# Dense attention: VectorE's order of maxima, divided outputs and a group's statistics in a slot

**Profiler page.** One profiled execution on the slowest core, in us unless ns is written; L12 is line 12 of the kernel. 1 busy time (PEld: TensorE's weight loads), 2 busy tenths in 40 slices (PEclk: granted clock), 3 DMA queues, 4 the chain that ended last, 5 costly groups with the idle time before them and its releaser, 6 DMA issues.

```text
span 1182.9 us, 35739 instructions
## 1 busy us (share of the span) xinstructions
PE 887.5 (75%) x14275; PEld 671.1 (57%) x14340; DVE 824.7 (70%) x2234; ACT 710.9 (60%) x1441; POOL 556.5 (47%) x583
## 2 busy tenths in 40 slices
PE   3687758878999664688988488988479956777683
PEld 2455547736777444255675256766268834555673
DVE  4676747888878797678877577757656757776563
ACT  5877546765655665666557476656356765765331
POOL 3474755456567345254351422221560575657334
PEclk9797759988999877799999699989679966987797
DMA  4330142231010000100001000000033221110133
GB/s 110 92 95 28 53 111 80 58 86 29 29 38 21 32 23 30 43 22 12 4 4 46 1 3 4 4 4 1 30 104 96 74 68 49 37 37 24 58 94 88
DMA packets 63040, 53.75 MB, mean 45 GB/s; under 512 B 13915, under 2 KB 51291, under 8 KB 62685
## 3 DMA queue, kind: packets, MB, share of 16 engines
q1 hardware_dynamic: 57100, 42.25, 12.6%
q0 software_dynamic: 4096, 8.40, 2.4%
q10 hardware_dynamic: 1683, 0.81, 0.3%
HBM read 34.22 MB, written 16.25 MB: 43 GB/s over the span
## 4 chain that ended last, share of the span: by engine, by line
PE 36%; DVE 29%; ACT 13%; issue 11%; POOL 6%; DMA 4%; POOLq 1%; ACTq 0%; DVEq 0%; SPq 0%
PE psum L741 12%; PE psum L1324 5%; DVE area L2039 3%; POOL sorted_in L2993 3%; PE psum L1342 2%; DVE stats L2020 2%; ACT xn L1439 2%; PE psum L883 2%; DVE negm L2180 2%; DVE area L2324 1%; DVE area L2212 1%; PE psum L748 1%; PE psum L965 1%; ACT area L1415 1%; DVE area L2363 1%
## 5 line engine op out<-in xcount | busy, mean ns | idle before, releaser
L1415 ACT ACTIVATE area<-psum 128x512 bf16<-128x512 f32 (+2 forms) x164 | 85.6, 537 | 121.2 <-PE psum L741 61.6
L2039 DVE TENSOR_TENSOR area<-psum,area 128x512 bf16<-128x512 f32 (+3 forms) x156 | 92.7, 618 | 39.8 <-ACT area L1415 38.5
L1599 ACT ACTIVATE area<-psum 77x1024 f32<-77x1024 f32 (+1 forms) x96 | 92.7, 1017 | 22.1 <-PE psum L894 14.4
L2693 DVE TENSOR_TENSOR area<-area 128x512 bf16<-128x512 f32 x106 | 74.0, 703 | 44.9 <-ACT area L1935 32.4
L2793 POOL TENSOR_TENSOR moe<-stage,moe 128x512 bf16<-128x512 f32 x47 | 54.6, 1163 | 105.9 <-ACT moe L1410 105.9
L1324 PE MATMUL psum<-xT_hi,moe 128*128 128x128 bf16 x848 | 99.1, 228 | 4.7 <-DVE xT_lo L2039 2.8
L2786 POOL TENSOR_SCALAR rstd<-moments 128x4 f32<-128x4 f32 (+1 forms) x49 | 13.5, 275 | 153.3 <-DVE moments L2024 150.2
L1324 PE MATMUL psum<-xT_lo,moe 128*128 128x128 bf16 x424 | 84.9, 228 | 0.0
L1342 PE MATMUL psum<-moe,area 128*128 x424 | 84.2, 279 | 0.3 <-DVE area L2693 0.3
L1324 PEld LDWEIGHTS psum<-xT_hi,moe 128*128 x848 | 76.9, 103 | 9.9 <-issue 6.5
L2920 POOL TENSOR_TENSOR area<-area 128x640 bf16<-128x640 f32 x64 | 79.4, 1263 | 0.0
(11 more groups left out here) (278 smaller groups left out, 3054.1 us busy)
## 6 DMA issues: line engine op xcount, KB each, us to landing
area<-sorted_in SPq DMA_DIRECT2D x22, 256.0 KB, 4.0
sorted_out<-area SPq DMA_DIRECT2D x22, 256.0 KB
stage<-in_w_L0m SPq DMA_DIRECT2D x16, 256.0 KB, 2.8
stage<-in_w_L2m SPq DMA_DIRECT2D x16, 256.0 KB, 2.7
stage<-in_w_L3m SPq DMA_DIRECT2D x16, 256.0 KB, 2.7
sorted_in<-area SPq DMA_DIRECT2D x2, 1472.0 KB, 7.4
stage<-in_w_L2a SPq DMA_DIRECT2D x8, 320.0 KB, 3.3
stage<-in_w_L1x SPq DMA_DIRECT2D x6, 320.0 KB, 3.0
```

The source lines that it names most:

```text
L1415: ins = act.activation(out, bank, ACT.Copy)
L1599: act.activation(A.PF[n % 4][0:A.L, :].rearrange("p (k n) -> p k n", k=2), K.ST[0:A.L, 2 * half:2 * half + 2, :], ACT.Exp, scale=A.scale). ...
L2039: ins = dve.tensor_tensor(out, bank, high, ALU.subtract)
L2693: dve.tensor_tensor(R.HL[u], R.HF[u], upper(R.HF[u]), ALU.subtract).then_inc(K.tile_split, tiles.one())
```

**Old kernel.**

- median of three runs: 1185.57 us (1183.19 to 1192.4)
- the profiled execution: 1184.6 us, span 1182.9 us
- VectorE (DVE) busy: 824.7 us, 70% of the span
- TensorE (PE) busy: 887.5 us, 75%
- ScalarE (ACT) busy: 710.9 us, 60%
- GpSimd (POOL) busy: 556.5 us, 47%
- chain that ended last, by engine: PE 36%, DVE 29%, ACT 13%, issue 11%, POOL 6%, DMA 4%
- on that chain: DVE statistics, line 2020: 2%
- on that chain: DVE maxima, line 2363: 1%

**Task.**

```python
x = x + _L0_xattn_ref(_layernorm(x), ctx_512, ctx_512, ...)   # "L0x"; L3x has the same form
...
def _L0_xattn_ref(q, k, v, ...):      # q, k, v projected, split into 16 heads of 8
    ...
    scores = jnp.einsum('bhqd,bhkd->bhqk', qh, kh) * scale
    attn = jax.nn.softmax(scores, axis=-1)
    out = jnp.einsum('bhqk,bhkd->bhqd', attn, vh)
    ...
    return concat @ Wo + bo
```

**Modification.** In VectorE's `dense`, the statistics of the group ahead and of the finished group move from the head of the slot to behind the first two row maxima and the divided outputs. In GpSimd's `dense`, the roots that belong to them move from the head of the slot to between the two low parts of the exponentials. No instruction is added or taken away.

```diff
@@ -2394,17 +2394,17 @@
         values(0)
         for b in range(B + 4):
             ahead = b // GB + 1
-            if A.begun <= ahead < NG and b % GB == 0:
-                g_stats(ahead)
             done = A.finished(b, 0)
-            if done is not None:
-                tokens_stats(A.then, done)
             if A.late is not None and b in (2, 3):
                 add_own(A.late, b)
             if b < B:
                 row_maxima(b, (0, 1))
             if 0 <= b - 3 < B:
                 outputs(b - 3)
+            if A.begun <= ahead < NG and b % GB == 0:
+                g_stats(ahead)
+            if done is not None:
+                tokens_stats(A.then, done)
             if b >= 4:
                 turn_outputs(b - 4)
             if b < B:
@@ -2921,17 +2921,18 @@
 
         for b in range(B + 4):
             ahead = b // GB + 1
-            if A.begun <= ahead < NG and b % GB == 0:
-                rstd(slice(0, 128), group(ahead))
-            done = A.finished(b, 0)
-            if done is not None:
-                rstd(slice(0, 128), group(done))
             if b < B and b % GB == 0:
                 late_values_lo(b // GB)
             if A.late is not None and b == 0:
                 gather(A.late, 3)
             if 0 <= b - 2 < B:
                 exponentials_lo(b - 2, 0)
+            if A.begun <= ahead < NG and b % GB == 0:
+                rstd(slice(0, 128), group(ahead))
+            done = A.finished(b, 0)
+            if done is not None:
+                rstd(slice(0, 128), group(done))
+            if 0 <= b - 2 < B:
                 exponentials_lo(b - 2, 1)
             if 16 <= b < 20:
                 scatter(A.then, 0, range(2 * (b - 16), 2 * (b - 16) + 2))
```

**After the run.** Change in run time: +1.0%.

| | before | with the change |
|---|---|---|
| median of 33 runs each | 1184.48 us (1177.56 to 1193.22) | 1196.96 us (1191.92 to 1205.32) |
| ratio to before, 95% interval | | 1.0104 [1.0086, 1.0123] |
| profiled execution's span | 1182.9 us | 1198.2 us |
| first divided output to last, first dense stage | 101.12 us | 108.25 us |
| the same, second dense stage | 97.25 us | 104.69 us |

What follows compares the result with a forecast made beforehand. VectorE, running without a gap through the slot shown, was taken to limit the gain; about 3 us won on keys against about 1.6 us for late shifts left 1 to 2 us of 1185.6, so 1184.2 us, range 1180.0 to 1189.0.

Steps and rivals of the forecast that it cites:

- VectorE runs without a gap in the slot: Dense slot shown: moved statistics, 1.18 us each, win little, as the last two maxima end at 86.95 us whatever the order.
- the wait of 0.31 us ahead of the keys' low part: Dense slot shown, at 87.26 us: the wait that bringing the next keys sooner on TensorE can remove.
- TensorE can bring the next keys sooner: Dense stages: banks of first maxima and outputs come 1.2 to 2.4 us earlier; 0.3 us each over 11 statistics, about 3 us won.
- the later root: Dense slots without keys between: the shift comes some 0.4 us late, ScalarE's normed tokens behind it; four slots cost about 1.6 us.
- The strongest way to a slower kernel that the prediction named: Roots behind a waiting exponential: VectorE stands at the shift 0.5 us more in 11 cases, keys win nothing; 1190 us.

**Why the prediction was wrong.**

**That VectorE runs without a gap in the slot, so that moving the statistics wins little there: right.** In slot 8 of the first stage VectorE had no idle time before the change from the statistics to the last two maxima, and all that the prediction hoped for was the wait of 0.31 us ahead of the keys' low part.

**That TensorE can bring the next keys sooner, for about 3 us in 11 statistics: wrong.** The four PSUM banks go round in turn, and the keys take the bank of the turned outputs. VectorE empties that bank behind the statistics, now as before, so the keys' matmuls waited 2.29 us for it in slot 8, and the wait ahead of the keys' low part was 0.58 us instead of 0.31. Which bank the next step takes had to be followed one turn further. The sum was too large besides: the 11 statistics fall in nine slots, and only five of them have keys, so that 0.3 us each would have come to 1.5 us. This gain that never came is not the loss, though: with the statistics put behind the turned outputs the keys' matmuls no longer waited in slot 4, and the kernel took 1198.8 us.

**That the later root costs about 0.4 us in four slots, 1.6 us in all: wrong, and this is the step that failed.** The lateness was nearly right: in the last two slots of each stage with statistics (12 and 16), VectorE waited 0.48 to 0.61 us more for the root, 2.1 us in all, although the prediction had not counted the late values' low part of 1.12 us, which in slot 12 now also goes ahead of the root. But the prediction timed the shift by the end of the root and took its length as given. What its sum had at nothing is what the late shift then meets: five of the shifts, of 0.32 to 0.91 us before, took 1.21 to 1.25.

The main cause of the loss is that VectorE's shift now meets GpSimd's second low part: the root ends, GpSimd goes on at once, the shift starts 0.02 to 0.07 us behind the start of the low part and stands until that low part of 1.25 us has ended. Of the ten shifts between the first and the last divided output of the two stages, seven took 1.21 us or more, where two did before; free of the meeting one takes 0.16. VectorE and ScalarE work in order, so the normed tokens and the next exponentials came later with it: ScalarE stood 25.2 us at shifts in the two stages instead of 13.7. Holding the low part back until the shift was done, with both new orders left in place, brought the kernel from 1197.0 to 1185.5 us, a ratio to before of 0.9996 [0.9968, 1.0024]. GpSimd's new order alone, with VectorE's old one, took 1194.4 us. VectorE's new order alone, with GpSimd's old one, took 1194.6 us: there TensorE waited 6.3 us for late low parts instead of 2.4, and the shift in slot 12 met the late values' low part and took 1.08 us.

The row for it was there before the change. In slot 8 of the first stage the two shifts together took 0.91 us, from 87.73 to 88.64 us, while GpSimd's two low parts ran from 87.30; the first shift ended at 88.57, just behind the first low part, which by the mean of the two (2.47 / 2) ended at 88.53. A four-column instruction that takes 0.8 us is being held by something, and the prediction read that row for its start alone.

The Trainium skill has this: "SBUF — State Buffer", section "Who interferes with whom", says that a VectorE instruction with two inputs in SBUF contends with a GpSimd instruction that reads SBUF, and the section "SBUF: two separate sides" that the one which starts first keeps the shared port for its whole length. This case's traces agree for the low parts: the shift, whose moments and root both lie in SBUF, took 0.16 us alone, 0.68 behind a low part cut into pieces of 0.70 and 1.21 behind a whole one of 1.25; the maxima, which read PSUM alone, took 479 to 480 ns on average in both kernels. They do not agree for the root, and there the measurement decides. GpSimd makes it from SBUF too, and with the statistics put behind the turned outputs, a shift ran from 92.89 to 93.04 us, in 0.15 us, while the record of a root lasted from 92.31 to 93.35. Why that one, of four columns, does not hold a shift was not tested.

**The strongest way to a slower kernel that the prediction named: near.** It said that the roots come behind an exponential that is still waiting, and VectorE stands at the shift 0.5 us more in each of 11 cases, for 1190 us. The place was right and the size too small. A reason of that kind held once, in slot 0 of the first stage, where the root came behind a late values' low part that GpSimd had to wait for, and VectorE stood 1.43 us at the shift; in slots 4, 8 and 12 of both stages GpSimd began the first low part of the exponentials without a wait.

**How the meeting came to cost 12 us is not settled to the end.** The ten shifts grew by 3.4 us in length (6.1 to 9.5), and the root's lateness added waits ahead of them; ScalarE's waits grew by 11.5 us. A part of the loss may come through TensorE's clock; this is not shown. Between the divided outputs of slots 12 and 14 of the first stage, TensorE took 10.51 us for 117 matmuls at a mean granted clock of 0.64, between the two levels of 1.2 and 2.4 GHz, where before it took 7.56 us for 118 at 1.00, with no time at the lower level. The two stretches, with TensorE's busy time and the granted clock (PEclk), before and with the change:

```profile
core 0: us, PE busy (x) PEld busy (x) DVE busy (x) ACT busy (x) POOL busy (x), PEclk, DMA share, GB/s
119.74:129.02 9.28, 7.56 (x118) 5.64 (x116) 5.70 (x17) 7.09 (x15) 8.89 (x9) 1.00 0.10 32
```

```profile
122.73:136.87 14.14, 10.51 (x117) 8.19 (x116) 7.72 (x25) 7.64 (x16) 10.70 (x11) 0.64 0.17 50
```

In the second stage, which lost as much, the mean clock did not fall (0.84 for 0.83), and with the low part held back that stage took 101.2 us instead of 104.7 at a mean clock of 0.80, so there the gain did not come from the clock. What share of the loss the clock has in the first stage was not isolated.

**What to carry to other kernels.**

Where a small VectorE instruction waits for a GpSimd result, look at what GpSimd does next. If that is a long instruction that reads SBUF, and the VectorE instruction reads two operands from SBUF, the consumer can be caught behind it until it ends, as seven of ten shifts were here (1.21 us or more for 0.16), and everything in order behind the consumer with it. A wait that lets the short one through first can be worth more than an early start of the long one; here it cost GpSimd 0.27 us in slot 12 and gave back 11.5 us in all. And before work is moved behind a step that frees a buffer, follow the ring to see which later step takes the buffers that are still behind it.

**What the runs showed that was not expected.**

- A 128x4 VectorE instruction, the shift, took between 0.15 and 1.25 us in the changed kernel, by what GpSimd was doing, and the profile counts the time in which it was held as busy.
- Each half of the change loses alone (ratios of 1.0065 and 1.0086). With VectorE's new order alone GpSimd stood 2.87 us at the head of slot 12, TensorE waited 6.3 us for low parts, and the shift met the late values' low part (1.08 us). With GpSimd's new order alone the shift met the second low part (1.21 us).
- The same matmuls took 82.13 us of TensorE in the first dense stage with the change and 76.92 us before, at a mean granted clock of 0.75 and 0.82.
